# Early-fusion block on one core: the normalised rows of the residual on GpSimd instead of VectorE

**Profile.** The page is one execution under the profiler, slowest core; times in us unless marked ns, Lnnn a source line. Parts: engine busy times, 40 slices in busy tenths (PEclk is TensorE's granted clock), DMA queues, the critical chain, the costliest instruction groups (busy, mean ns, idle before and its releaser), DMA issues.

```text
span 653.8 us, 16076 instructions
## 1 busy us (share of the span) xinstructions
PE 559.7 (86%) x4649; PEld 447.9 (69%) x4650; DVE 371.9 (57%) x1852; ACT 342.0 (52%) x984; POOL 204.0 (31%) x210
## 2 busy tenths in 40 slices
PE   6598886987788798787896999999999999999295
PEld 4366554656556465655675777889999999999174
DVE  7245688585775858577388574333443434444067
ACT  1138876675775767675655022255555555556021
POOL 7400404021435334223318355012222222222460
PEclk9798998898989899898987899999999999999599
DMA  8939999400101010010100126156777777674753
GB/s 269 259 127 311 349 349 349 143 2 11 37 1 44 1 36 8 2 46 2 45 2 1 43 75 223 43 186 202 219 210 204 221 210 213 214 209 142 221 177 113
DMA packets 67247, 90.18 MB, mean 138 GB/s; under 512 B 5856, under 2 KB 48320, under 8 KB 67072
## 3 DMA queue, kind: packets, MB, share of 16 engines
q1 hardware_dynamic: 61824, 75.51, 38.2%
q0 software_dynamic: 5376, 14.11, 6.3%
HBM read 51.37 MB, written 38.22 MB: 137 GB/s over the span
## 4 chain that ended last, share of the span: by engine, by line
PE 27%; issue 27%; DVE 25%; POOL 8%; ACT 7%; another core or an unknown queue 3%; DMA 2%; SPq 1%; DVEq 0%; POOLq 0%; ACTq 0%
PE ps L674 9%; POOL eod L655 7%; PE ps L843 5%; ACT arena L1183 4%; DVE arena L1518 3%; DVE arena L1566 2%; PE ps L784 2%; ACT arena L1222 2%; PE ps L798 2%; DVE stats L1478 2%; PE ps L759 1%; PE ps L723 1%; PE ps L791 1%; DVE arena L1522 1%
## 5 line engine op out<-in xcount | busy, mean ns | idle before, releaser
L1183 ACT ACTIVATE arena<-ps 128x512 f32<-128x512 f32 (+3 forms) x249 | 123.0, 544 | 148.1 <-PE ps L851 27.8
L655 POOL DMA_INDIRECT eod<-arena,backi x48 | 46.5, 968 | 155.7 <-DVE arena L1890 155.4
L1104 PE MATMUL ps<-arena 128*128 128x128 f32 x768 | 93.8, 275 | 0.7 <-ACT arena L1183 0.7
L1113 PE MATMUL ps<-arena 128*128 x384 | 91.0, 379 | 0.0
L1395 ACT ACTIVATE arena<-ps,eb1T 128x128 f32<-128x128 f32 x192 | 54.9, 368 | 68.7 <-issue 61.1
L1104 PEld LDWEIGHTS ps<-arena 128*128 128x128 f32 x768 | 89.6, 192 | 1.1 <-ACT arena L1183 1.0
L1222 ACT ACTIVATE arena<-arena,low 128x164 f32<-128x164 f32 x256 | 85.9, 432 | 1.5 <-DVE low L1518 1.5
L595 POOL DMA_INDIRECT xg<-xrow,slots x48 | 47.4, 987 | 95.5 <-DVE slots L1612 83.3
L1113 PEld LDWEIGHTS ps<-arena 128*128 128x128 f32 x384 | 69.1, 190 | 8.0
L1890 DVE SCALAR_TENSOR_TENSOR arena<-ps,share,eb2w 128x256 f32<-128x256 f32 x48 | 23.2, 484 | 86.7 <-PE ps L1113 59.9
L1518 DVE CUSTOM_DVE_ANT_0 arena<-ps,maskt 128x164 f32<-128x164 f32 x256 | 66.1, 323 | 4.2 <-issue 4.1
(11 more groups left out here) (205 smaller groups left out, 906.1 us busy)
## 6 DMA issues: line engine op xcount, KB each, us to landing
arena<-in_ew SPq DMA_DIRECT2D x56, 512.0 KB
xg<-blank SPq DMA_DIRECT2D x21, 1088.0 KB, 13.1
arena<-xg SPq DMA_DIRECT2D x48, 136.0 KB
arena<-eod SPq DMA_DIRECT2D x8, 512.0 KB
out<-arena SPq DMA_DIRECT2D x16, 128.0 KB
arena<-in_patches SPq DMA_DIRECT2D x3, 432.0 KB
arena<-eod SPq DMA_DIRECT2D x8, 144.0 KB
arena<-in_eb SPq DMA_DIRECT2D x1, 1024.0 KB, 9.0
```

What stands on the lines that cost most here:

```text
L655: pool.indirect_dma_start(out=eod, out_offset=bass.IndirectOffsetOnAxis(ap=backi[:, t:t + 1], axis=0), in_=eo[t % 2], in_offset=None).then ...
L1104: last = pe.matmul(ps[:, 1 + p, m * 128:(m + 1) * 128], w1[p][:, k, m * 128:(m + 1) * 128], tokT[p][:, k, :], start=(k == 0), stop=(k == 1))
L1113: last = pe.matmul(ps[:, 4 + p, 0:D], hidT[p][:, k, :], w, start=(k == 0), stop=(k == 3))
L1183: return act.activation(o, i_, ACT.Copy)
```

**Timings so far.**

| What | Value |
|---|---|
| Median of three runs | 659.79 us |
| Profiled execution: time, span | 655.69 us, 653.8 us |
| TensorE matmul busy | 559.7 us (86%) |
| VectorE busy | 371.9 us (57%) |
| ScalarE busy | 342.0 us (52%) |
| GpSimd busy | 204.0 us (31%) |
| Chain that ended last | TensorE 27%, issue 27%, VectorE 25%, GpSimd 8%, ScalarE 7% |
| VectorE's normalisations on the chain (line 1566) | 2% of the span |

**Computes.**

```python
h = h + attention(layernorm(h))
x = layernorm(h)                                   # the residual of the feed-forward part
xn = layernorm(x) * ln_gamma + ln_beta
abel_out = gelu(xn @ abel_w + abel_b)
topw, topi = top_k(xn @ moe_gate_w + moe_gate_b, 2)
moe_out = sum over the two experts, then @ expm(gens[i]) for i in 0, 1, 2
gate = sigmoid(concat([abel_out, moe_out]) @ gc_w + gc_b)
out = h + x + abel_out * (1 - gate) + moe_out * gate
```

**Change tried.** GpSimd works out `x2w` itself, in three instructions behind the multiply and the add that give `xrow`, and waits for them before it adds `x2w` to the rows. VectorE keeps the three instructions for `x3w`. VectorE's wait for GpSimd's last use of a pair's values moves from `both_norms` to the start of the statistics of the next pair, since the mean in `mv` and the scale in `rstd` are now read by GpSimd too.

```diff
@@ finish_rows, GpSimd
                 step(pool.tensor_tensor(xr, x3w, gam[:].unsqueeze(1).to_broadcast(wide), ALU.mult))
                 pool.tensor_tensor(xr, xr, bet[:].unsqueeze(1).to_broadcast(wide), ALU.add).then_inc(s_xn_ready, 1)
+                for u in range(3):
+                    n = ROWS[u]
+                    last = pool.tensor_scalar(x2w[0:n, u, :], tile3(h_all, c, u), mv[0:n, u, 0:1], rstd[0:n, u:u + 1],
+                                              ALU.subtract, ALU.mult)
+                step(last)
                 pool.tensor_tensor(texts(h_all, c), texts(h_all, c), x2w[:, 0:2, :], ALU.add)
@@ add_attention, VectorE
                 step(dve.tensor_tensor(tile3(h_all, c, 2), tile3(h_all, c, 2), ysum[0:PROWS, 2, :], ALU.add))
+                dve.wait_ge(s_h_res, c + 1)
                 dve.memset(carry[:, 0:1], 0.0)
@@ both_norms, VectorE
                 refine(s_ln2_rs, c, rstd, 0, 6)
-                dve.wait_ge(s_h_res, c + 1)
                 for u in range(3):
                     n = ROWS[u]
-                    for x, r in ((x3w, 3 + u), (x2w, u)):
-                        last = dve.tensor_scalar(x[0:n, u, :], tile3(h_all, c, u), mv[0:n, u, 0:1], rstd[0:n, r:r + 1],
-                                                 ALU.subtract, ALU.mult)
+                    last = dve.tensor_scalar(x3w[0:n, u, :], tile3(h_all, c, u), mv[0:n, u, 0:1], rstd[0:n, 3 + u:4 + u],
+                                             ALU.subtract, ALU.mult)
                 last.then_inc(s_x2_ready, 1)
```

**Outcome.** Change in run time: -2.5%.

The kernel takes 644.23 us after the change (median of 10 runs, 638.96 to 646.44) and 660.82 us before (10 runs, 656.05 to 668.42). The ratio is 0.9748, with a 95% interval of 0.9706 to 0.979: 16.6 us faster by the medians. The profiled execution took 644.03 us, with a span of 642.2 us.

The account below looks back on a forecast made before the run. The prediction took the chain of waits through VectorE in the attention stage, 80 to 385 us, as the bound. Gains of 8, 3 and 4 us made 15 us at most, 8.5 us passed on: 651.3 us, range 643 to 660.

Parts of the forecast that it names:

- the two ways to gain: Attention stage: fewer VectorE normalising instructions, 8 us over eight pairs; unhindered choice of experts, 3 us and 4 us.
- Three instructions fewer on VectorE, about 1.0 us a pair: Attention stage: three of VectorE's six normalising instructions per pair go, about 1.0 us a pair, 8 us over eight.
- An open stretch for the choice of experts, 3 us over five middle pairs: Five middle pairs: VectorE chooses experts without being held up by GpSimd, about 0.6 us each, 3 us.
- The last pair's stalls, 4 us: Last pair's choice of experts: most of VectorE's stalls of 2.33, 1.13 and 1.17 us go, 4 us.
- GpSimd's postponed adds would then meet the generator sums: Last pair: GpSimd's later adds can meet the generator sums, one reason to discount the gain; no separate size.
- Passing on somewhat over half of 15 us, with nothing for the clock: Masks and copies may then wait for TensorE or ScalarE, so 8.5 us of 15 us arrives; no clock term.
- The 15 us before the discount: Attention stage: most the change could gain, from 8 us, 3 us and 4 us.
- That single-operand instructions of GpSimd (one tensor in) do not hold VectorE up: Attention stage: only two-operand instructions of both engines hold each other up; VectorE's add took its usual 0.69 us beside GpSimd's normalisation.
- the named way to 668 us: GpSimd's new instructions hold up VectorE's small ones, about 1.2 us each; about 668 us; slower by over 1% had 0.11.
- The cost of 1.3 us a pair: Slower case, each pair: five or six VectorE stalls against the 1.0 us saved, put at 1.3 us net.

Follow-up runs that it names:

- GpSimd's spacing alone: Kernel before, VectorE keeping its six normalising instructions, plus GpSimd's three single-operand instructions into a scratch tile nobody reads; 649.15 us, ratio 0.9909.

**Why the prediction held, and which of its steps missed.**

The prediction said 651.3 us with a range of 643 to 660, faster. The measured 644.23 us lies near the lower end, and the gain is 16.6 us where 8.5 us was forecast: the direction and the two ways to gain were right, their sizes and the clock were not. The main cause of the outcome is that VectorE releases TensorE sooner at the end of each pair's round 3: in the middle pairs through the three normalisations that VectorE no longer does, in the last pair because GpSimd's two-operand adds no longer hold VectorE up. Behind a shorter wait TensorE's clock also stayed up more often. With only VectorE's three instructions taken away (the residual left out), the kernel took 644.97 us beside 657.1 us for the kernel before, and with only GpSimd's three instructions added (into a tile that nobody reads) 649.15 us. TensorE's half-clock time between 60 and 460 us went from 47.7 us to 23.9 and 37.5 us in these two, and to 20.4 us with the change. Their gains of 1.56% and 0.91% make up the whole 2.52%, within intervals of some 0.8% either way.

- **Three instructions fewer on VectorE, about 1.0 us a pair: right in busy time, too small in what it is worth.** The group went from 2.02 to 1.05 us. The five intervals between middle pairs shrank by 8.6 us in all, and by 8.3 us with the instructions alone taken away: 1.7 us a pair. TensorE's wait for VectorE's copy fell from 1.65 to 0.98 us on average in these pairs. Much of the rest goes with the clock: near 225 us TensorE waited 1.98 us before and was granted 0.50 behind it; after, it waited 1.32 us and was granted 1.00.
- **An open stretch for the choice of experts, 3 us over five middle pairs: missed.** The one subtraction did fall from 0.79 to 0.28 us. But the choice as a whole did not get shorter: from its first copy to the copy behind it, it took 17.9 us in all over the five middle pairs before and 18.0 us after. Other small instructions wait there instead (a copy took 0.49 instead of 0.17 us), and two of the five hold an idle stretch of about 0.3 us that also shows without GpSimd's three instructions. With GpSimd's spacing alone the choices took 17.0 us, and the middle intervals lost 1.2 of 198.1 us, where 3 us had been counted.
- **The last pair's stalls, 4 us: right in kind, too small.** The choice of experts fell from 8.45 to 3.47 us, TensorE's wait of 4.84 us vanished, and the interval shrank from 36.93 to 30.16 us, by 6.8 us. The spacing alone gave 7.0 us there. That GpSimd's postponed adds would then meet the generator sums did come about, 2.18 and 2.15 us instead of 1.09 and 0.63 us, and the interval shrank all the same.
- **Passing on somewhat over half of 15 us, with nothing for the clock: the step that missed most.** I took it that TensorE or ScalarE would set the pace next and put the clock at nothing. How much the 27 us less at half clock are worth was shown apart from all else: with wide matmuls put into TensorE's waits in the kernel before, VectorE's work and the moment of its copy unchanged, half-clock time was 17.4 us and the kernel took 648.42 us beside 655.84 us. That is about 7 us for the clock alone (1 to 13 us by the interval), with 4.6 us in the middle intervals and 4.1 us in the last in the profiled execution. What is left of the middle pairs' 8.6 us, 4 us or more, is then the shorter work itself, since the wide matmuls held the clock in these pairs slightly better than the change does (0.98 against 0.97). That split is by difference, and the parts need not add exactly. If the 7 us carry over, about 10 of the 16.6 us are left for the work and the stalls, near the 8.5 us forecast. The 15 us before the discount then lie close to the measured gain by luck: the clock stands in for what was not passed on.
- **That single-operand instructions of GpSimd (one tensor in) do not hold VectorE up, against the named way to 668 us: right for whole instructions.** Small instructions of VectorE took up to about 0.3 us longer beside them. The cost of 1.3 us a pair named for that way was also added up wrongly: five or six stalls of 1.2 us less the 1.0 us saved come to 5 to 6 us. When GpSimd worked out the same rows with two two-operand instructions, it was quicker (2.94 against 3.63 us), the choice of experts took 6.13 us, TensorE waited 3.56 us, the middle intervals grew by 2.5 us a pair, and the kernel took 671.26 us beside 657.1 us: slower than before any change.

The Trainium skill, page "SBUF — State Buffer", section "Who interferes with whom", states that a VectorE instruction with two SBUF inputs contends with a GpSimd instruction that reads SBUF, and that the one to issue second waits until the first has finished. The trace agrees where both have two operands: a three-element subtraction took 1.18 us and ended with GpSimd's instruction. It does not agree for GpSimd's single-operand instructions of 1.22 us, beside which the same subtraction took 0.28 us, against 0.16 us where GpSimd did no arithmetic; the measurement decides here.

One thing stays open. From the last pair's multiply by gamma to the first expert's store, the profiled execution after the change took 58.14 us against 52.46 us before, in the matrix squarings. VectorE's and TensorE's timelines there:

```profile
383.68 0.69 DVE L1720 SCALAR_TENSOR_TENSOR arena<-arena,ps 128x512 f32<-128x512 f32 x1 [4.98 <-PE ps L848]
```

```profile
377.31 1.89 PE L848 MATMUL ps<-arena 128*128 128x256 f32 x8
```

The matmuls that VectorE waited for had ended at 379.2 us, 4.5 us before it went on, and no releaser is seen for that. The stretch took 52.6 to 55.6 us in the three traces with only VectorE's instructions, only GpSimd's spacing, or only the wide matmuls changed, and 59.2 us with the two-operand instructions. It took 58.3 us in the kernel before with many small matmuls in TensorE's waits, where VectorE waits 5.00 and 2.79 us at the same two places as after the change (4.98 and 2.81 us). So the long form also comes without the change; what brings it on stays open.

**What to carry to other kernels.**

Read the wait of TensorE ahead of a stretch and the granted clock behind it together: 0.7 us off a wait of 1.7 us, on average, was worth 1.7 us a pair here, in part because the matmuls behind it no longer ran at half clock. When work moves to GpSimd beside a busy VectorE, the kind of operands matters more than GpSimd's own time: the same rows cost 27 us more as two two-operand instructions than as three slower single-operand ones (671.26 against 644.23 us, in separate series; ratios of 1.0223 and 0.9748 to the kernel before). And check the stage where a helper's instructions follow one another without a break, since the last pair's interval gave 6.8 of the 16.8 us that were gained from the first pair's multiply by gamma to the last pair's.

**What the runs showed of the hardware.**

- TensorE gained from matmuls whose results nobody reads. Four of 256 columns in each wait of about 2 us, and ten in the long one, made the kernel 1.1% faster (648.42 against 655.84 us, interval 0.15 to 2%). Twenty of 28 columns took 5.68 us a time and made it 7.3% slower, and the clock fell while they ran: 0.59 from 198 to 204 us, with TensorE busy throughout.
- Before the change TensorE was granted 0.50 from 354 to 364 us behind a wait of 4.84 us, and from 226 to 230 us behind one of 1.98 us; after it, 1.00 behind one of 1.32 us near 225 us. The Trainium skill, page "TensorE: Matmul & The Clock Gate", section "HAM oscillation — how this bites in real kernels", describes a matmul kernel whose waits for data leave TensorE at the low clock behind them. The trace agrees for the wait of 4.84 us. The wait alone does not settle it, though: behind one of 1.30 us at 147.6 us after the change the clock was low for 3.4 us.
- A VectorE conversion of six elements took 2.33 us before the change, across three GpSimd adds in a row (of the generator sums, 2.08 us together), while a two-operand one of 24 elements took 1.13 us and ended at 350.96 us, about where a GpSimd add of 1.32 us did (350.92 us).
